# Tiles of 128 slots instead of 256 in the grouped stage of a mixture-of-experts kernel

**Trace summary.** One profiled execution on the slowest core, in us unless ns is written; L12 is line 12 of the kernel. 1 busy time (PEld: TensorE's weight loads), 2 busy tenths in 40 slices (PEclk: granted clock), 3 DMA queues, 4 the chain that ended last, 5 costly groups with the idle time before them and its releaser, 6 DMA issues. The chain is left out here.

```text
span 1056.9 us, 23949 instructions
## 1 busy us (share of the span) xinstructions
PE 856.9 (81%) x8133; PEld 530.5 (50%) x8133; DVE 721.8 (68%) x1386; ACT 549.6 (52%) x1033; POOL 584.6 (55%) x674
## 2 busy tenths in 40 slices
PE   4989888898898878888888258788889878888875
PEld 2555555555555444444444147777775434344442
DVE  1457676676876689876877237777435888778785
ACT  3565455454656454544544125555555665656454
POOL 6254565645741237778877124444446766667562
PEclk8999898898998899999999769999999999999897
DMA  4042433514200012222222148899981111121111
GB/s 139 13 190 69 178 106 115 187 36 175 65 9 2 7 26 56 51 55 52 54 57 54 22 99 205 202 208 196 200 173 31 42 37 48 38 55 41 42 38 36
DMA packets 148878, 90.03 MB, mean 85 GB/s; under 512 B 89073, under 2 KB 141489, under 8 KB 146737
## 3 DMA queue, kind: packets, MB, share of 16 engines
q1 hardware_dynamic: 140592, 72.03, 26.4%
q0 software_dynamic: 8192, 16.79, 5.7%
HBM read 25.07 MB, written 44.04 MB: 65 GB/s over the span
## 5 line engine op out<-in xcount | busy, mean ns | idle before, releaser
L856 ACT ACTIVATE v_z<-ps 128x512 f32<-128x512 f32 (+1 forms) x256 | 151.9, 593 | 247.6 <-PE ps L1583 145.0
L628 POOL TENSOR_TENSOR k_st<-w_in,q_st 88x512 f16<-88x512 f32 (+1 forms) x124 | 146.8, 1184 | 208.8 <-ACT q_st L862 185.3
L862 ACT ACTIVATE q_st<-w_in 128x512 f16<-128x512 f32 (+1 forms) x256 | 159.6, 624 | 75.3 <-DVE w_in L1204 70.6
L1182 DVE TENSOR_TENSOR v_z<-v_z,ps 128x512 f32<-128x512 f32 x176 | 120.6, 685 | 58.7 <-PE ps L1583 52.9
L637 POOL DMA_INDIRECT slot_rows_in<-xrow,sum_r x128 | 131.7, 1029 | 36.5 <-issue 34.8
L1581 PE MATMUL ps<-x2t_hi,w_hi 128*128 128x512 f16 x384 | 150.0, 391 | 1.9 <-DVE v_z L1182 1.7
L1583 PE MATMUL ps<-x2t_hi,w_lo 128*128 128x512 f16 x384 | 149.8, 390 | 0.0
L1582 PE MATMUL ps<-x2t_lo,w_hi 128*128 128x512 f16 x384 | 149.7, 390 | 0.0
L648 POOL DMA_INDIRECT stage<-slot_rows_out,sum_r x128 | 126.7, 990 | 36.9 <-issue 30.8
L1581 PE MATMUL ps<-q_st,w_hi 128*128 128x512 f16 x184 | 72.9, 396 | 73.5 <-POOL k_st L628 38.3
L954 DVE TENSOR_REDUCE negmax<-ps 128x8 bf16<-128x1024 f32 x64 | 78.3, 1223 | 74.8 <-PE ps L1356 70.8
(11 more groups left out here) (190 smaller groups left out, 1803.9 us busy)
## 6 DMA issues: line engine op xcount, KB each, us to landing
slot_rows_in<-xrow SPq DMA_DIRECT2D x16, 1024.0 KB, 7.2
w_in<-w_all_dram SPq DMA_DIRECT2D x48, 184.0 KB, 3.2
slot_rows_out<-x2tf SPq DMA_DIRECT2D x16, 256.0 KB, 2.5
slot_rows_out<-xn SPq DMA_DIRECT2D x16, 256.0 KB, 3.4
slot_rows_out<-o_t SPq DMA_DIRECT2D x16, 256.0 KB, 2.9
slot_rows_out<-v_st SPq DMA_DIRECT2D x16, 256.0 KB, 2.7
stage<-w_hi SPq DMA_DIRECT2D x176, 8.0 KB
p_s<-w_lo SPq DMA_DIRECT2D x176, 8.0 KB
```

The lines of the kernel that those rows point to most:

```text
L628: g.tensor_tensor(h_lo[at[0], at[1], :], h_f[at[0], at[1], :], h_hi[at[0], at[1], :], ALU.subtract).then_inc(s_hl, 1)
L856: a.activation(sg[rows, k, :], bank(k)[rows, :], ACT.Silu).then_inc(s_sg, 1)
L862: a.activation(h_hi[rows, k, :], h_f[rows, k, :], ACT.Copy).then_inc(s_hh, 1)
L1182: v.tensor_tensor(gu[:, k, :], sg[:, k, :], bank(2 + k), ALU.mult).then_inc(s_gup, 1)
```

**Timings so far.**

| | before |
|---|---|
| median of 3 runs | 1058.65 us |
| profiled execution: time / span | 1059.04 / 1056.9 us |
| busy PE / DVE / ACT / POOL | 856.9 / 721.8 / 549.6 / 584.6 us |
| granted TensorE clock, mean | 0.939 |
| DMA | 90.03 MB, mean 85 GB/s |
| store of one group / one clearing store | 256.0 KB / 1024.0 KB |
| first and last gate matmul of a group | 618.8 and 789.2 us |

**Reference program.**

```python
# x, ctx (32, 128, 128); 16 heads of 8; 64 experts of width 88, 8 per token; 2 shared experts
x = x + xattn(layernorm(x), ctx, ctx, mask, Wq, bq, Wk, bk, Wv, bv, Wo, bo)
h = layernorm(x).reshape(4096, 128)
scores = sigmoid(h @ gate_w.T)                 # (4096, 64)
choice = scores + gate_bias                    # 8 groups of 8 experts; best 4 groups by their top two
top = top_k(where(in_best_groups, choice, 0), 8)
w = take(scores, top); w = 2.5 * w / sum(w)
rw = zeros(4096, 64).at[top].add(w)
expert_out[e] = (silu(h @ Wg[e].T) * (h @ Wu[e].T)) @ Wd[e].T      # 64 experts
x = x + einsum("eth,te->th", expert_out, rw) + mlp(h, Sg, Su, Sd)  # shared: width 176
```

**Patch.** A tile of one expert has 128 slots instead of 256. A group stays at 512 slots, so it has four tiles instead of two; the padding falls, and the static bound on tiles goes from 128 to 192, which is 48 groups instead of 64. The slot buffers have 24576 rows instead of 32768, and are cleared by 12 stores of 1 MB instead of 16. Both rows of offsets come from one matmul and lie on two partitions instead of one.

```diff
--- before.py
+++ after.py
@@ -49,7 +49,7 @@
 
 SC = 4
 ST = SC * CB
-SL = 256
+SL = 128
 TG = CT // SL
 NJ = SC * CT // SL
 NT = (SC * CT * TK + NE * (SL - 1)) // SL
@@ -62,6 +62,8 @@
 NI = N_LAST + DM // 2 * RB
 XB = 4
 ZR = NT * SL // (128 * ST)
+ZL = ZR // (NC - 3)
+ZF = ZR - ZL * (NC - 3)
 
 
 CHAIN_FIRST, CHAIN_SECOND, CHAIN_INNER = 4, 20, 25
@@ -136,7 +138,7 @@
         above, tiles = sb("above", [NE, NJ], F32), sb("tiles", [NE, 1], F32)
         tiles_b = sb("tiles_b", [NE, 128], F16)
         passed = sb("passed", [NE, NT], F16)
-        off_i = sb("off_i", [1, 2, NT], I32)
+        off_i = sb("off_i", [2, NT], I32)
 
 
         x_in, m_in = staged(0, CT, F32, D), staged(CT, CT, I32, T)
@@ -363,7 +365,6 @@
         xs = nc.dram_tensor("slot_rows_in", (NT * SL, 2 * D), F16, kind="Internal").ap()
         ys = nc.dram_tensor("slot_rows_out", (NT * SL, D), F32, kind="Internal").ap()
         xs_z = xs.rearrange("(k p i) d -> k p (i d)", p=128, i=ST)
-        assert ZR == 1 + (NC - 3) * (ZR // (NC - 3))
 
         @block.sync
         def _(sp):
@@ -414,11 +415,12 @@
             load_x(2)
             load_ctx(2)
             sp.wait_ge(s_rz, 1)
-            clear_rows(ZR - 1)
+            for k in range(ZF):
+                clear_rows(k)
             with sp.Fori(1, NC - 2) as c:
                 load_mask(c + 1)
-                for k in range(ZR // (NC - 3)):
-                    clear_rows((c - 1) * (ZR // (NC - 3)) + k)
+                for k in range(ZL):
+                    clear_rows((c - 1) * ZL + (ZF + k))
                 pieces((c - 1) * (NU // WB) + 1)
                 load_x(c + 2)
                 pieces((c - 1) * (NU // WB) + 2)
@@ -1085,7 +1087,7 @@
             def keep_offsets():
                 place, done = MAIN
                 dve.wait_ge(s_of, 1)
-                v.tensor_copy(off_i[:, :, :].rearrange("p k t -> p (k t)"), place[0:1, 0:2 * NT]).then_inc(done, 1)
+                v.tensor_copy(off_i[:, :], place[0:2, 0:NT]).then_inc(done, 1)
 
             def make_keys(h):
 
@@ -1439,10 +1441,7 @@
             def find_offsets(done, place=MAIN):
                 wait(pe, s_c2, 1)
                 wait(pe, place[1], done)
-                for k in range(2):
-                    ins = t.matmul(place[0][0:1, k * NT:(k + 1) * NT], steps[:, k:k + 1],
-                                   passed[:, :], start=True, stop=True)
-                ins.then_inc(s_of, 1)
+                t.matmul(place[0][0:2, 0:NT], steps, passed[:, :], start=True, stop=True).then_inc(s_of, 1)
 
             def find_places(h, done, place=MAIN):
 
@@ -1703,7 +1702,7 @@
                     pe.wait_ge(s_b6, after(NC - 1, "offsets"))
                 for k, size in enumerate((EI, D)):
                     _, values = nc.values_load_multi_w_load_instructions(
-                        off_i[0:1, k, first:first + 2 * TG], engines=[mybir.EngineType.PE],
+                        off_i[k:k + 1, first:first + 2 * TG], engines=[mybir.EngineType.PE],
                         min_val=0, max_val=size * (NE - 1),
                         skip_runtime_bounds_check_because="sums of the constant steps end at the last expert's columns")
                     for i in range(2 * TG):
```

**Estimate beforehand.** The grouped stage was taken as bound by DMA, 0.90 busy, with TensorE also near its limit: 16 groups fewer give 43 us, less added register work, a gain of 36 us. Predicted 1024 us, range 1012 to 1041.

**Effect.** The edit cost 0.52% of the run time.

The kernel with tiles of 128 slots takes 1065.1 us (median of 16 runs, 1057.11 to 1068.32) against 1058.56 us (16 runs) before: ratio 1.0052, 95% interval 1.003 to 1.0074. It is slower by half a per cent, where 3.3% faster was forecast, and the time lies outside the range.

What follows compares the result with a forecast made beforehand.

Steps and rivals of the forecast that it cites:

- The part that held: Grouped stage: 16 groups fewer at an unchanged 2.66 us, with equal DMA and other-engine work per group, give 43 us.
- The time behind the stage: After the grouped stage: everything only moves forward; TensorE's granted clock there, 0.86, may take back a few us.
- The step that failed: Grouped stage, TensorE: doubled offsets and register operations add 0.1 to 0.2 us a group, so 48 x 2.8 = 134 us.
- The stream was priced at 2.0 us: TensorE's matmuls in a new group: 12 x 0.11 + 12 x 0.055 us, so the stream stays near 2.0 us.
- The pace was taken as one limit with a little added: Grouped stage: the old 2.66 us a group, plus 0.1 to 0.2 us of TensorE register work, gives 2.8 us.
- A third reading: TensorE before the change, 120 us: idle 27.4 us to issue, 13.2 to VectorE and 9.1 to the load, beside its stream.
- The forecast's own way to a slower kernel: Grouped stage: sequencer sets short matmuls' pace; 4.8 us a group, stage 230 us, kernel about 1118 us; slower given 0.04.
- The transposed loads: Grouped stage: 256 KB of slot rows loaded by transpose per group, within DMA traffic near its limit, busy 0.90.
- The clock: Rival in the follow-up runs: lower granted clock in the grouped stage; constant offsets would then gain under 10 us.

**Why the forecast of a gain was wrong.**

**The main cause.** The change moved the limit of the grouped stage from the DMA engines, where it mostly was, to TensorE's sequencer, which forms the weight address of each tile in registers and reads the tile offsets. With constant offsets in place of the registers (other experts' weights are multiplied, in the same number of matmuls), and all else of the new tiling kept, the kernel took 1015.22 us and not 1065.1, and the stage 130.4 us and not 178.3. The register work thus costs 47.9 us there, against 10.8 us in the old tiling (170.4 us, and 159.6 with constant offsets).

**The sum of a new group, 3.71 us.** With constants the matmuls follow each other at about 0.056 us, so 36 make 2.0 us. With every address formed but the offsets read only once, a group takes 152.7 / 48 = 3.18 us with TensorE shown busy nearly all the time: 1.2 us for the register work of 12 addresses, 0.1 us each on the average. About 0.07 us of that stands in every tile: three matmuls with their address take some 0.24 us, and 0.17 us with a constant one, 0.8 us a group. The other 0.4 us a group stands mostly at three places, where a tile follows the one before after 0.30 to 0.34 us: from up to down, from down to the next group, and once within the up tiles; what the sequencer does there stays open. The reads add (178.3 - 152.7) / 48 = 0.53 us. Between the starts of two pairs in the middle of the stage it is 7.6 us against 6.4, so 1.2 us a pair, which is two loads of 590 ns. The profile shows 37 to 51 ns for the first register operation of a tile and 32 ns for the second, together about the 0.07 us.

The Trainium skill, "Perfetto Trace Analysis", Sequencer-only Instruction (DRAIN, etc), says that the profiler reports only the execute part of such an instruction, not its fetch, decode and wait. No run here shows such a hidden part: 0.17 us is the pace of the matmuls and not of the sequencer, so the 0.07 us is the least that an address costs it.

**The part that held.** The work per group on the other engines and in DMA stayed, and 16 groups at 2.66 us are 42.6 us. Without register work 40.0 us of that appear (170.4 to 130.4). The time behind the stage hardly changed either, 267.7 and 266.1 us from the last gate matmul to the end. The stage moved by 48 x (3.71 - 2.66) - 42.6 = 7.8 us, and its bounds give 7.9.

**The step that failed.** The forecast held that the doubled offsets and register operations cost 0.1 to 0.2 us a group over the old pace; they cost 1.05 us. Two readings led there.

- The stream was priced at 2.0 us because the old down matmuls of 128 columns followed each other at 0.055 us, register addresses included. But in the old tiling two blocks of a tile shared one address: one set for six matmuls of 128 columns, or for three of 256 (0.33 us). The new tiling has one set for three of 128, which last 0.17 us, and the sequencer needs about 0.24 us for three matmuls and a set. An address that was hidden in both old forms is hidden in neither new one.
- The pace was taken as one limit with a little added. TensorE already had 2.0 us of stream and half of a gap of 1.2 us in each 2.66 us, together 2.6 us (a part of the gap may have been a wait for the loads). There was hardly any room left on TensorE, and what was added to it counted nearly in full.

A third reading was wrong too, though it stands in no term of the forecast's sum. The idle time of TensorE in 120 us before the change was told as three losses side by side: 27.4 us put down to issue, 13.2 to VectorE and 9.1 to the load. The first is the idle time ahead of the weight loads and the other two that ahead of the matmuls, so they are two views of the same gaps. One gap stands in both, here with 1.02 and 0.85 us:

```profile
702.22 0.12 PEld L1641 LDWEIGHTS ps<-xrow,w_hi 128*88 x1 [1.02 <-issue]
702.23 0.30 PE L1641 MATMUL ps<-xrow,w_hi 128*88 128x256 f16 x1 [0.85 <-DMA xrow<-slot_rows_in]
```

In those 120 us, 45 groups have 90 us of stream, so there were about 30 us of gaps and not 50.

The forecast's own way to a slower kernel named this mechanism, at 0.15 us an address and 2 us of reads a pair. The runs give about 0.1 us an address and 1.1 to 1.2 us of reads a pair. It was the right rival with too high a price, and got too small a chance.

**What did not do it.** The transposed loads: TensorE waited for one of them once in the whole stage, and the DMA share fell from 0.90 to about 0.7. The clock: it was granted at 0.88 and 0.91 in two windows of the new stage, but with the offsets read only once it was 1.00 and a group still took 3.18 us, and with constants it was 0.96 at 2.72 us. Nor do the 0.53 us for the reads hide a cost of the clock: in the new tiling, pairs of groups in which about 31 matmuls ran at the lower level lasted 7.64 us (median of nine), and pairs without such a stretch 7.63 us (median of twelve). TensorE made the time up within the pair, as matmuls behind such a stretch follow each other at 0.055 us until it has caught up with the sequencer.

**The costs do not add.** From the new tiling, taking away 504 of 576 addresses gave 43.2 us, taking away 46 of 48 reads gave 25.6, and both 47.9. Once the addresses are gone the transfers are the limit and hide the reads (4.7 us); while they are there, each read stands nearly in full (25.6 us for 46 reads, 0.56 us each, with 0.59 us shown).

**What to carry to other kernels.**

When a tiling with offsets from registers is made finer, count the register work per array time, not per byte or per group: here 0.07 us for each address in a run of tiles (0.1 us on the average of a whole group) and 0.59 us for each load of eight values, against 0.17 us for the three matmuls that an address serves. Before shrinking the tile, see whether the address can serve more matmuls or more columns; padding saved is worth nothing if the sequencer then sets the pace. And a spacing read in one place carries over only with its ratio of matmuls to register operations.

**What the runs showed of the hardware.**

- A register load from SBUF by TensorE's queue took 327 ns at the least for four values and 585 for eight, so by an estimate from these two about 65 ns for each further value. The Trainium skill, "DMA: Bandwidth & Descriptors", Latency and other measured facts, gives a floor of about 600 ns for such a load; the 327 ns measured here is below that, and the measurement decides.
- With constant addresses, pairs of weight load and matmul of 128 columns ran at 0.055 to 0.06 us each for a whole group. The Trainium skill, "TensorE: Matmul & The Clock Gate", Back-to-back issue gap, gives some 81 ns for such pairs and some 56 ns for an isolated one; the trace here shows the lower for the pairs as well.
- With the offsets read only once, TensorE is shown busy for 39.8 of 40 us while its sequencer sets the pace: the matmuls' modelled ends, 0.22 us after their starts, cover starts that are 0.06 to 0.09 us apart. A full busy share was not a full array.
- A stretch of about 31 matmuls at the lower clock level, 0.11 us apart and not 0.055, did not lengthen the pair of groups it stood in (median 7.64 us, against 7.63 us for pairs without one): behind it, matmuls with register addresses followed each other at 0.055 us until TensorE had caught up with its sequencer.
